# Second feed-forward stage computed expert by expert over sorted tokens, with its routing spread over the second attention

## What was changed

ffn1 is routed like ffn0. Token rows of groups 0 to 2 form one set and those of group 3 another, 63 and 31 tiles (94), each of one expert. A tile is loaded, transposed, multiplied once (unsplit, 352 columns of gate and up), passed through silu and product, transposed in two parts, multiplied by the down weights and stored. Each token then gathers 4 rows. In attn1 the steps 28 to 40 of groups 1 to 3 hold the routing of the group before on VectorE, and steps 39 to 53 its 16 scatters on GpSimd; group 3's routing is done at the start of ffn1. The shared expert runs unsplit, for two groups ahead of the tiles and for two behind them. The buffers of the sorted rows (26,624 and 10,240 rows) are cleared during attn0. Several ordering semaphores of VectorE become one.

```diff
+SETS1 = ((0, (GROUPS - 1) * TILES), ((GROUPS - 1) * TILES, GROUPS * TILES))
+SETTILES1 = tuple((hi - lo) * K1 + E1 - 1 for lo, hi in SETS1)
+REGION1 = tuple((hi - lo) * P for lo, hi in SETS1)
...
+SHARED_ORDER = (GROUPS - 1, 0, 1, 2)
...
+ADDS1 = {(73, 0): 0, (76, 0): 1, (79, 0): 2, (82, 0): 3, (85, 1): 0, (88, 1): 1, (91, 1): 2}
...
             load_ctx(att0, it, len(att0.units))
+        for rows, n in zip(rows1, ROWS1):
+            sp.dma_start(rows.rearrange("(p r w) d -> p r (w d)", p=P, w=2),
+                         zeros[:, :].unsqueeze(1).to_broadcast([P, n // (2 * P), 2 * D]))\
+              .then_inc(sems["ffn1"].cleared, 16)
...
+        def tile1_at(i):
+            return sp.value_load(tile_row1[0:1, i:i + 1], min_val=0, max_val=ROWS1[set_of_tile1[i]] - P)
+        def load_tile1(i):
+            if i == 0:
+                sp.wait_ge(f1.table, 1)
+                for g in range(GROUPS - 1):
+                    sp.wait_ge(f1.scattered[g], 16 * K1 * TILES)
+            if i == SETTILES1[0]:
+                sp.wait_ge(f1.table, 2)
+                sp.wait_ge(f1.scattered[GROUPS - 1], 16 * K1 * TILES)
+            if i >= XRING:
+                sp.wait_ge(f1.x_turned, i - XRING + 1)
+            sp.dma_start(x_tile1[:, i % XRING, :], rows1[set_of_tile1[i]][bass.ds(tile1_at(i), P), :])\
+              .then_inc(loads_of(i, True)[0], 16)
+        def store_tile1(i):
+            sp.wait_ge(f1.tile_out, i + 1)
+            sp.dma_start(rows1[set_of_tile1[i]][bass.ds(tile1_at(i), P), :], y_tile1[:, i % YRING, :])\
+              .then_inc(stores_of(i, True)[0], 16)
+        for i in range(XRING - 1):
+            load_tile1(i)
+        for i in range(NTILES1):
+            if i + XRING - 1 < NTILES1:
+                load_tile1(i + XRING - 1)
+            store_tile1(i)
...
                     gather(GATHER_STEPS[it, step])
+                if att is att1 and ahead is not None and it >= 1 and step >= F_SCATTER:
+                    for n in range(step - F_SCATTER, TILES * K1 if step == DONE - 1 else step - F_SCATTER + 1):
+                        scatter1(it - 1, n)
...
+        def scatter1(g, n):
+            s = sems["ffn1"]
+            if n == 0:
+                if g == 0:
+                    pool.wait_ge(s.cleared, 32)
+                pool.wait_ge(s.slots, g + 1)
+            pool.indirect_dma_start(
+                rows1[set_of_group(g)],
+                bass.IndirectOffsetOnAxis(ap=slot_i1[:, g * TILES * K1 + n:g * TILES * K1 + n + 1], axis=0),
+                xn1[:, g % 2, n // K1, :], None).then_inc(s.scattered[g], 16)
+        def gather1(g, n):
+            s = sems["ffn1"]
+            if g >= 2 and n == 0:
+                pool.wait_ge(s.added, g - 1)
+            pool.indirect_dma_start(
+                gathered1[:, g % 2, n, :], None, rows1[set_of_group(g)],
+                bass.IndirectOffsetOnAxis(ap=slot_i1[:, g * TILES * K1 + n:g * TILES * K1 + n + 1], axis=0))\
+                .then_inc(gathers_of(g, n // K1)[0], 16)
+        def ffn1():
+            s = sems["ffn1"]
             pool.wait_ge(att1.s.scores, FIRST + GROUPS * ITEMS)
-            for blk in range(BLOCKS1):
-                if blk == 5:
-                    pool.wait_ge(att1.s.pv, FIRST + GROUPS * att1.sets)
-                split(sems["ffn1"], blk, [(w[:, blk, :], wup_split[:, blk, i, 0, :], wup_split[:, blk, i, 1, :])
-                                          for i, w in enumerate((wgate, wup))])
-                if blk == LN_SPLIT:
-                    ln(sems["ffn1"], 1)
-            ln_ahead(sems["ffn1"], nxt)
+            pool.memset(hid1[:, :, I1:2 * P], 0.0).then_inc(cleared, 1)
+            for n in range(TILES * K1):
+                scatter1(GROUPS - 1, n)
+            stored_to(s, SETTILES1[0])
+            for g in range(GROUPS - 1):
+                for n in range(TILES * K1):
+                    gather1(g, n)
+            stored_to(s, NTILES1)
+            for n in range(TILES * K1):
+                gather1(GROUPS - 1, n)
         ln(att0.s, 0)
         attention(att0, sems["ffn0"])
...
+                        if ahead[0] is s:
+                            pe.wait_ge(s.xnT_ready, FIRST + it + 2)
+                        positions1(it - 1, 7)
+                    if step == F_TURN:
+                        ln(f1, 7, it)
+                    if step == F_ROUTER:
+                        router(f1, 7, wr1[:, :], E1, it)
                 project(it, step, ahead)
                 if ahead is not None and ahead[0] is sems["ffn0"]:
...
+            def turn_tile(i):
+                pe.wait_ge(*loads_of(i, True))
+                if i >= 1:
+                    pe.wait_ge(s.tile_x, i)
+                pe.transpose(bank[7][:, 0:P], x_tile1[:, i % XRING, :], ident[:, :]).then_inc(s.x_turned, 1)
+            def expert_of(i):
+                if i == SETTILES1[0]:
+                    pe.wait_ge(s.table, 2)
+                return pe.value_load(tile_expert1[0:1, i:i + 1], min_val=0, max_val=E1 - 1)
+            def tile_up(i):
+                pe.wait_ge(s.tile_x, i + 1)
+                if i >= 2:
+                    pe.wait_ge(s.tile_hid, i - 1)
+                mine = bass.ds(expert[i], 1)
+                pe.matmul(bank[i % 2][:, 0:UP1], xT1[:, i % 2, :], wexp[:, mine, :].rearrange("p e i -> p (e i)"),
+                          start=True, stop=True).then_inc(s.tile_up, 1)
+            def turn_hidden(i):
+                pe.wait_ge(s.tile_hid, i + 1)
+                if i >= 2:
+                    pe.wait_ge(s.tile_ht, i - 1)
+                for c in range(2):
+                    ins = pe.transpose(bank[2 + i % 2][:, c * P:(c + 1) * P], hid1[:, i % 2, c * P:(c + 1) * P], ident[:, :])
+                ins.then_inc(s.h_turned, 1)
+            def tile_down(i):
+                pe.wait_ge(s.tile_ht, i + 1)
+                if i >= 2:
+                    pe.wait_ge(s.tile_out, i - 1)
+                mine = bass.ds(expert[i], 1)
+                pe.matmul(bank[4 + i % 2][:, 0:D], hT1[:, i % 2, 0, :], wdn[:, mine, 0, :].rearrange("p e d -> p (e d)"),
+                          start=True, stop=False)
+                pe.matmul(bank[4 + i % 2][:, 0:D], hT1[0:64, i % 2, 1, :],
+                          wdn[0:64, mine, 1, :].rearrange("p e d -> p (e d)"), start=False, stop=True)\
+                    .then_inc(s.tile_down, 1)
...
+            turn_tile(0)
+            turn_tile(1)
+            pe.wait_ge(s.table, 1)
+            expert = {0: expert_of(0), 1: expert_of(1)}
+            pe.wait_ge(s.hid, 3 * SHARED_AHEAD)
+            pe.wait_ge(s.summed, SHARED_AHEAD)
+            tile_up(0)
+            for i in range(NTILES1):
+                if i + 2 < NTILES1:
+                    turn_tile(i + 2)
+                if i + 1 < NTILES1:
+                    tile_up(i + 1)
+                turn_hidden(i)
+                if i >= 1:
+                    tile_down(i - 1)
+                if i + 2 < NTILES1:
+                    expert[i + 2] = expert_of(i + 2)
+            tile_down(NTILES1 - 1)
+            pe.wait_ge(s.tile_ht, NTILES1)
+            shared_up(2)
...
+            def turned_x(i):
+                act.wait_ge(s.x_turned, i + 1)
+                if i >= 2:
+                    act.wait_ge(s.tile_up, i - 1)
+                act.activation(xT1[:, i % 2, :], bank[7][:, 0:P], ACT.Copy).then_inc(s.tile_x, 1)
...
+            def y_out(i):
+                act.wait_ge(s.tile_down, i + 1)
+                if i >= YRING:
+                    act.wait_ge(*stores_of(i - YRING, True))
+                act.activation(y_tile1[:, i % YRING, :], bank[4 + i % 2][:, 0:D], ACT.Copy).then_inc(s.tile_out, 1)
...
+        def slots1(g, b):
+            i, first = set_of_group(g), g * TILES
+            shape = [P, TILES, K1, E1]
+            dve.wait_ge(f1.counted, g + 1)
+            place = bank[b][:, 0:TILES * E1].rearrange("p (t e) -> p t e", e=E1)
+            region = key_index[:, 0:E1].unsqueeze(1).to_broadcast([P, TILES, E1])
+            dve.scalar_tensor_tensor(out=score[:, :, :], in0=region, scalar=float(REGION1[i]), in1=place,
...
+            order.link(ins)
+            dve.tensor_tensor(of_slot, picked, score[:, :, :].unsqueeze(2).to_broadcast(shape), ALU.mult)
+            order.link(dve.tensor_tensor(of_share, picked, combine_ahead[:, :, :].unsqueeze(2).to_broadcast(shape), ALU.mult))
+            order.link(dve.tensor_reduce(slot_f1[:, :].rearrange("p (t k) -> p t k", k=K1), of_slot, AX.X, ALU.add))
+            dve.tensor_copy(slot_i1[:, first * K1:(first + TILES) * K1], slot_f1[:, :]).then_inc(f1.slots, 1)
+            order.link(dve.tensor_reduce(share1[:, first:first + TILES, :], of_share, AX.X, ALU.add))
...
+                        route_ranks(order)
+                    if step == F_CHOICE:
+                        route_choice(it - 1)
+                    if step == F_SLOTS:
+                        slots1(it - 1, 7)
+                    if step == F_TABLE and it == GROUPS - 1:
```

(171 more changed lines are left out.)

525 lines of the change are left out of this document (266 added, 259 removed).

## What the kernel has to compute

```python
def _L1_ffn_ref(hidden_states, gate_w, gate_bias, gate_proj, up_proj, down_proj, shared_gate_w, shared_up_w, shared_down_w):
    E, K, G, TG, NS, H, I = 16, 4, 4, 2, 2, 128, 176
    ...
    x = hidden_states.reshape(-1, H)
    topk_idx, topk_w = _gate(x, gate_w, gate_bias)
    combine_w = (jax.nn.one_hot(topk_idx, E, dtype=x.dtype) * topk_w[..., None]).sum(1)
    g = jnp.einsum('th,eih->tei', x, gate_proj)
    u = jnp.einsum('th,eih->tei', x, up_proj)
    act = jax.nn.silu(g) * u
    y = jnp.einsum('tei,ehi,te->th', act, down_proj, combine_w)
    sg = x @ shared_gate_w.T
    su = x @ shared_up_w.T
    y = y + jax.nn.silu(sg) * su @ shared_down_w.T
    return y.reshape(orig_shape)

x = x + jnp.tanh(g_xattn[0]) * _L0_xattn_ref(_layernorm(x), ctx_1024, ctx_1024, mask, ...)
x = x + jnp.tanh(g_ffn[0]) * _L0_ffn_ref(_layernorm(x), ...)
x = x + jnp.tanh(g_xattn[1]) * _L1_xattn_ref(_layernorm(x), ctx_1024, ctx_1024, ..., _lenS2)
x = x + jnp.tanh(g_ffn[1]) * _L1_ffn_ref(_layernorm(x), ...)
```

## Where the time went without the edit

| | before |
|---|---|
| time, median of 3 | 1044.46 us (1039.06 to 1044.58) |
| profiled execution: time, span | 1041.22 us, 1039.4 us |
| mean granted TensorE clock | 0.940 |
| PE busy | 904.6 us (87%) |
| VectorE (DVE) busy | 693.7 us (67%) |
| ScalarE (ACT) busy | 550.0 us (53%) |
| GpSimd (POOL) busy | 443.1 us (43%) |

### Its profile

How to read it: one execution, slowest core, us unless ns; L and a number is a source line. 1 busy time by engine, 2 the same in 40 slices (tenths; PEclk the granted TensorE clock), 3 DMA queues, 4 the chain that set the end, 5 groups by cost and what they waited for, 6 DMA issues and landing times.

```text
span 1039.4 us, 20892 instructions
## 1 busy us (share of the span) xinstructions
PE 904.6 (87%) x6648; PEld 703.5 (68%) x6648; DVE 693.7 (67%) x2501; ACT 550.0 (53%) x1608; POOL 443.1 (43%) x572
## 2 busy tenths in 40 slices
PE   4789798887778897997998995998789999999997
PEld 1446455565667786875785773786678778778886
DVE  2588888888745246468758666747756857749655
ACT  4789797964443343486756754758223232232221
POOL 3669686966705812057647635436550000000000
PEclk9589899988899999998999998999989999999999
DMA  8897001000112221100000005000000000000000
GB/s 267 288 386 262 1 1 34 2 1 2 49 64 81 64 71 42 44 24 9 12 9 16 12 6 216 1 2 2 1 1 1 1 11 2 11 1 2 11 1 11
DMA packets 47930, 52.54 MB, mean 51 GB/s; under 512 B 5072, under 2 KB 44496, under 8 KB 47056
## 3 DMA queue, kind: packets, MB, share of 16 engines
q1 hardware_dynamic: 45776, 47.02, 13.2%
q0 software_dynamic: 2048, 4.20, 1.4%
HBM read 21.97 MB, written 29.23 MB: 49 GB/s over the span
## 4 chain that ended last, share of the span: by engine, by line
PE 67%; DVE 16%; issue 6%; POOL 4%; DMA 2%; ACT 2%; SPq 2%; DVEq 0%; ACTq 0%; POOLq 0%
PE bank L917 8%; PE bank L789 7%; PE bank L903 7%; PE bank L790 6%; PE bank L791 6%; PE bank L1157 5%; PE bank L942 4%; PE bank L984 3%; PE bank L1162 3%; DVE p L1572 3%; PE bank L856 3%; PE bank L934 3%; POOL rows_in L717 2%; PE bank L1064 2%; DVE acc L1812 2%
## 5 line engine op out<-in xcount | busy, mean ns | idle before, releaser
L646 POOL TENSOR_TENSOR p<-p,rden 128x512 f32<-128x512 f32 (+2 forms) x384 | 254.9, 694 | 133.5 <-DVE rden L1564 132.7
L1261 ACT ACTIVATE p<-p,nmax 128x256 f32<-128x256 f32 (+1 forms) x512 | 240.9, 477 | 59.4 <-DVE nmax L1572 59.0
L1572 DVE CUSTOM_DVE_ANT_0 p<-bank,mask 128x256 f32<-128x256 f32 (+1 forms) x512 | 175.6, 380 | 66.5 <-PE bank L903 65.9
L1385 ACT ACTIVATE silu<-bank 128x512 f32<-128x512 f32 x108 | 64.5, 599 | 181.0 <-PE bank L791 180.7
L917 PE MATMUL bank<-ident,p 128*128 128x128 f32 x896 | 149.2, 298 | 11.8 <-issue 5.8
L917 PEld LDWEIGHTS bank<-ident,p 128*128 128x128 f32 x896 | 109.8, 151 | 45.5 <-issue 25.0
L1812 DVE SCALAR_TENSOR_TENSOR acc<-bank,combine,acc 128x128 f32<-128x128 f32 x256 | 72.0, 343 | 45.0 <-PE bank L1162 41.7
L1261 ACT ACTIVATION_READ_ACCUMULATOR p<-p,nmax 128x1 f32 x512 | 99.5, 194 | 0.0
L789 PE MATMUL bank<-x_high,wup_split 128*128 128x512 f32 x216 | 90.0, 417 | 10.1 <-DVE hidden L1902 9.2
L625 POOL TENSOR_TENSOR rstd<-vareps,minus_half 128x4 f32<-128x4 f32 x13 | 13.3, 1026 | 199.1 <-DVE vareps L1430 199.1
L1902 DVE TENSOR_TENSOR hidden<-silu,bank 128x512 f32<-128x512 f32 x108 | 70.6, 683 | 34.5 <-PE bank L791 26.5
(11 more groups left out here) (245 smaller groups left out, 1798.7 us busy)
## 6 DMA issues: line engine op xcount, KB each, us to landing
rows_in<-zeros SPq DMA_DIRECT2D x1, 8192.0 KB, 35.6
rows_out<-zeros SPq DMA_DIRECT2D x1, 8192.0 KB, 49.6
w<-in_w SPq DMA_DIRECT2D x2, 2304.0 KB, 13.8
rows_in<-zeros SPq DMA_DIRECT2D x1, 3072.0 KB, 11.3
rows_out<-zeros SPq DMA_DIRECT2D x1, 3072.0 KB, 19.8
x_tile<-rows_in SPq DMA_DIRECT2D x46, 64.0 KB, 1.8
rows_out<-y_tile SPq DMA_DIRECT2D x46, 64.0 KB, 1.6
ctxT<-in_ctxT SPq DMA_DIRECT2D x8, 256.0 KB, 3.6
```

The source lines that it names most:

```text
L646: ins = pool.tensor_tensor(pn, pn, inv, ALU.mult)
L1261: act.activation(pn, pn, ACT.Exp, bias=nmax[:, n % ITEMS, qt:qt + 1], scale=-1.0, accum_out=den[:, n % ITEMS, qt:qt + 1]).then_inc(s.exped, 1)
L1572: ins = dve.tensor_tensor_reduce(att.p[:, n % att.pbuf, lo:lo + wd], src[:, lo:lo + wd], mask, -1.0, -2 * NEG, ALU.add, ALU.min, accum_out ...
```

## On the chip

| | before | after |
|---|---|---|
| time, median | 1044.52 us (1039.06 to 1049.22) | 1110.90 us (1107.68 to 1117.64) |
| profiled execution: time, span | 1041.22 us, 1039.4 us | 1117.64 us, 1115.8 us |
| granted TensorE clock | 0.940 | 0.892 |
| PE / VectorE busy in the span | 904.6 / 693.7 us | 899.9 / 665.9 us |
| ScalarE busy | 550.0 us | 574.2 us |

A forecast was written before the change was run, and what follows sets the result against it. The prediction took the sync engine's issue of table-addressed DMAs to bound ffn1's tile loop, in place of TensorE in the dense stage. 1044 - 37 (ffn1) + 20 (attn1) = 1027 us, range 995 to 1062 us.

The forecast's parts named there:

- ffn1 shorter by 37 us: ffn1: 26 + 8 + 202 + 27 = 263 us instead of 300, so 37 us saved.
- attn1 longer by 20 us: attn1's last three groups: added routing, slots, normalization and scatters cost 20 us in all.
- I put the loss at 6 to 7 us a group: attn1, last three groups: each gets 15 to 20 us of VectorE work and 16 scatters, losing 6 to 7 us.
- clumps of wide operations that hold up the masks: attn1: clumped wide VectorE operations delay masks TensorE waits for; loss put at 6 to 7 us a group.
- a risk in the tile loop: ffn1's tile loop, half idle: TensorE's clock falls, a tile takes 2.4 instead of 2.2 us, 19 us more.
- 94 tiles at the pace of the sync engine's issues: ffn1's tile loop: load and store of 1.1 us each, 2.2 us a tile, about 202 us less five early loads.
- 8 us for slots and table: ffn1: group 3's slots and table inside the loop hold up about 8 us more.
- The two ends of ffn1: ffn1 around the loop: 26 us of group 3 routing ahead; 27 us of gathers, landing, adds, output store behind.
- The term that it was held against: Dense ffn1 in the kernel before: the last 300 us, with TensorE setting the end.
- The strongest way to the other side: Whole kernel: attn1 loses 45 us, lowered clock adds 19 us in the tile loop, 1071 us; chance of slower 0.24.
- The clearing of the new buffers in attn0: attn0: the clearing lies off the path.

## Afterwards

### Why the prediction was wrong

The prediction was 1027 us, with the kernel 17 us faster: ffn1 shorter by 37 us and attn1 longer by 20 us. Measured: attn1 longer by 53 us and ffn1 longer by 14 us, 66 us in all (1110.9 against 1044.5 us).

**The main cause: routing work placed in the second attention, at steps where VectorE had almost no time to give.** Between the ends of group 0 and group 3 the attention went from 214.3 to 267.4 us. Leaving out only the ranking of experts on VectorE gave back 29.0 of these 53 us, leaving out the 48 scatters on GpSimd alone 5.9 us, leaving out both 39.5 us, and the ranking put alone into the kernel before made it 31.4 us slower. The ranking is about 31 us of VectorE time, so nearly every microsecond of it came out as time of the kernel.

**The step that failed first: "I put the loss at 6 to 7 us a group".** It was 17.5 to 18.0 us. I had read VectorE's load from a window of 60 us, 41.88 us busy, and took the remaining 30% as room at the steps where the routing goes. But a group isn't even. In the kernel before, the five steps of group 1 that were given the rankings take 10.34 us, with TensorE busy throughout and VectorE busy 8.60 us, so that 1.7 us were free for some 10.5 us of rankings; in group 3 it was 1.5 us. In the changed kernel the same steps take 19.60 us, VectorE busy 18.78 and TensorE 11.65. Behind them TensorE was full already before the change (33.45 of 33.90 us to the end of group 1), so it could not catch up, while VectorE was busy only 17.98 us: the average had mixed the two stretches. Also the reason that I gave, clumps of wide operations that hold up the masks, failed: TensorE does wait 6.6 us behind one such clump, but with the same operations spread one to a step the kernel took 1110.3 us, the same as with clumps, and VectorE was busy 9.7 of 10 us there all the same. The Trainium skill, in Perfetto Trace Analysis under Optimizing Scalar/DVE Operations, says that breaking up instructions may allow work to be completed sooner where these engines aren't saturated but cause bubbles on others. With VectorE at 9.7 of 10 us no help was to be expected by that sentence, and none came.

**The clock fell with it.** With rankings and scatters of the first three groups left out, TensorE did the same number of instructions in 190.8 us busy at a granted clock of 0.95; in the changed kernel it needed 205.8 us at 0.87. TensorE stood idle for VectorE and came back at a lower clock (0.74 in the 10 us behind the ranking). How much of these 15 us reached the kernel's time is not shown. The prediction had the clock fall only as a risk in the tile loop; there it was 0.93, in a loop whose pace TensorE did not set.

**"94 tiles at the pace of the sync engine's issues": right in mechanism.** A load and a store a tile with addresses from a table, issued 1.12 us apart, do set the loop: with the stores left out, the loop went from 222.8 to 171.5 us with the same work on TensorE, and the kernel from 1110.9 to 1062.3 us. TensorE was busy 187 of 223 us in the loop and still not its bound. The Trainium skill, in Perfetto Trace Analysis under Identifying the Most-Contended Engine, says that matmul busy share is not a good measure of how close a kernel is to roofline; in this loop a share of 84% did not make TensorE the bound. The size was off by 13 us: 202 us and 8 us for slots and table were forecast, and 222.8 us came, since the sync engine also waits for results: its first store is issued 5.4 us after the first up product, and behind that it waits 16.7 us in all until 1079 us.

**The two ends of ffn1 were mis-sized.** From the attention's last residual add to the first up product I had 26 us; it took 40.7 us (815.4 to 856.1). The layer norm, transposes, router and sigmoid of group 3 ahead of its routing (8.8 us, until 824.2 us) were not in the list that the 26 us came from, and the shared expert's products wait between the routing's pieces, in VectorE's order. Behind the last up product I had 27 us; it took 36.9 us: the last stores are issued until 1084.0, the first of 16 gathers comes at 1086.4 and the last at 1105.4, 1.26 us apart as forecast, then the adds and the store of the output. Together with the loop: 263 us forecast, 300.4 measured.

**The term that it was held against was too large.** I counted 300 us for the dense stage, from 740 us. From the same mark as the new one, the residual add of group 3 at 752.8, it is 286.6 us; by then the dense stage had its first up products done, while the new stage starts behind the whole attention. In the changed kernel the output projection of group 3 even waits for the tile table, which shares its bank: TensorE is idle for 6.6 us until 804.8, then runs its 64 instructions in 9.8 us instead of overlapping them with the attention's end.

**The strongest way to the other side was right in part, and in part by luck.** It put attn1's loss at 45 us (53 measured) and a tile at 2.4 us (2.37 measured), and so 1071 us; the two ends of ffn1 and the wrong baseline were missing. The 2.4 us came out for another reason than the one given, a lowered clock of TensorE: the pace was that of the sync engine's issues and its waits. The clearing of the new buffers in attn0 was said to lie off the path, and does within what the runs can tell: attn0 ends at 269.6 to 272.2 us in five runs with the clearing, and without it at 269.3 us in the kernel before and at 271.8 us in that kernel with the rankings added.

What stays open: the 13.5 us that attn1 keeps without rankings and scatters were not divided among slots, table, layer norm, router and TensorE's waits for the shared bank. Whether the store issues on another engine would give the 51 us of the loop was not tried, and neither were rankings placed later in each group.

### What to carry to other kernels

Read an engine's room at the very steps where work is to go, in windows no longer than the work's own stretch, and see whether the engines behind it have time to catch up; an average over a whole group hides that its parts have different limits. If that engine is already busy 8 to 9 of 10 us there and TensorE is full, count added work in full and add something for TensorE's clock, and don't expect a finer placement to help. A loop of small tiles with table addresses is first a count of DMA issues: here, with two issues of 1.12 us a tile, the stage took 300.4 us against 286.6 us of the dense one, and with the stores left out 251.8 us. The routing, the head and the tail have to be paid on top of the loop.

### What the runs showed of the hardware that was not expected

An unsplit fp32 product is dearer than the split one that it replaces. In the trace after, a 512-column product of the shared expert is recorded as two instructions, and at full clock the next one starts 0.86 us later (timeline, TensorE):

```profile
1083.21 1.02 PE L1301 MATMUL bank<-xnT_more,wsh_up 128*128 128x512 f32 x2
...
1084.07 1.02 PE L1301 MATMUL bank<-xnT_more,wsh_gate 128*128 128x512 f32 x2
```

In the kernel before, the three parts of a split 512-column product start 0.23 us apart, 0.69 us for the three:

```profile
857.17 0.39 PE L789 MATMUL bank<-x_high,wup_split 128*128 128x512 f32 x1
857.40 0.40 PE L790 MATMUL bank<-x_low,wup_split 128*128 128x512 f32 x1
857.64 0.40 PE L791 MATMUL bank<-x_high,wup_split 128*128 128x512 f32 x1
857.87 0.39 PE L789 MATMUL bank<-x_high,wup_split 128*128 128x512 f32 x1
```

So the unsplit form saves splitting work on other engines, not TensorE time. In the tile loop, whose up products are unsplit too, this did not show, as the sync engine sets the pace there.
